# The softmax division of an attention kernel moved from the probability rows to the value products' copy out

## The chip, the cores and the metric

The kernel runs on the 8 cores of one Trainium2 chip as one program with no exchange between cores. The metric is the device time in microseconds of the slowest core, as the median of several executions. PE is TensorE, DVE is VectorE, ACT is ScalarE, POOL is GpSimd and SP is SyncE, which here only issues DMAs. The TensorE clock is shown as a share of its full speed of 2.4 GHz; its other level is one half.

## What is computed

A batch of two sequences of 1024 tokens with 128 features passes a bidirectional state-space layer, and then four transformer layers, each with grouped attention and a mixture of 8 experts:

```python
L, H, NH, NKV, HD, FF, E, K = (4, 128, 16, 4, 64, 256, 8, 2)
scores = jnp.einsum('bhqd,bhkd->bhqk', q, k) / jnp.sqrt(jnp.asarray(HD, x.dtype))
scores = scores + causal_bias
attn = jax.nn.softmax(scores, axis=-1)
out = jnp.einsum('bhqk,bhkd->bhqd', attn, v)
out = out.transpose(0, 2, 1, 3).reshape(b, s, NH * HD)
return out @ wo
```

All is in float32. q and k carry a rotary embedding; the causal bias means that a tile of 128 queries needs only the key tiles up to its own.

## The kernel before

Four cores share a sequence; each computes the first three transformer layers whole and the last for its own 256 tokens. The state-space layer takes the first 140 us or so and isn't touched by the change.

Everything after it runs by one list of **slots**, written out by hand (`POSITIONS`, `QUADS`). Each engine has a loop `for k in range(NS)` over the slots and does in slot k what is due there at its own lag; the engines meet only through semaphores, and each engine, SP too, runs its instructions strictly in the order of the loop. A **unit** is one query head by one tile of 128 queries, with `nk` key tiles. Four units (two pairs of heads of one group) are a **quad**. The attention of a layer has 128 units in 32 quads: the first 64 units have 1 to 4 key tiles (here called narrow), the other 64 have 5 to 8 (wide).

For the unit of slot n:

- PE, slot n: `scores`, L1895, L1897 and L1902, into one or two of four PSUM banks.
- DVE, slot n: `maximum` (L1505), the negated row maximum.
- ACT, slot n: `exponentials` (L1127) into a ring of four buffers `prob`, with the row sum.
- DVE, slot n+1: `probabilities`: a reciprocal of the row sum (L1512) and the division of the whole row, 128 x 128nk (L1516).
- PE, slot n+3: `transposes` (L1918), 128 x 128 each, which wait for the division (`s_p`). ACT copies them out in the same slot (L1111).
- PE, slot n+5, for the last unit of a quad: `times_values` (L1932), the value products of all four units. The result lies transposed: 64 features of each head on the partitions, queries along the free dimension.
- ACT, slot n+6, for the quad: `quad_out` (L1098) copies 128 x 256 from PSUM to `o_t`, from which the output projection (`wo`, L1859) reads.

Beside the units stand side tasks. A rotary **item** (`qk`) makes a block of queries or keys: a product on the PE (L1801 to L1803), a copy on ACT (L1078), four **swap** DMAs of 64 KB that SP issues (L736), products with cosine and sine on the DVE or POOL (L641, L645), their sum on POOL (L901), a rounded high part on ACT or POOL (L1088, L896) and a low part on the DVE (L1491, L1498). An item of slot 63 is one whose product on the PE stands in the 63rd slot after the layer's first unit. SP also issues the loads of weights, each behind a wait for its buffer. The experts' part follows each layer's attention (L1801, L1141, L1528, L1968, L1155, L912).

## Time and profile before

| | |
|---|---|
| median of 3 runs | 1451.91 us (1445.36 to 1492.19) |
| span of the profiled execution, slowest core | 1450.6 us (cores: 1433.5 to 1450.6) |
| PE busy | 1291.2 us, 89% |
| DVE busy | 1080.8 us, 75% |
| ACT busy | 987.9 us, 68% |
| POOL busy | 420.8 us, 29% |
| first maximum of layers 0 to 3 | 157.9, 538.3, 913.7 and 1307.5 us |

The page and the rows below are those of core 6, the slowest. Times in its rows are microseconds from the start of the span. An engine's busy time over the whole span mixes parts with different limits, so the table by stage below is read first; in the chain, a share is that of the time on the path that ended last.

### The profile page before, as it was taken

How to read it: one execution, taken by the hardware profiler on the slowest of the kernel's cores; microseconds unless marked ns; L12 is line 12 of the kernel's file. 1: busy time of each engine (PE TensorE's matmuls, PEld its weight loads, DVE VectorE, ACT ScalarE, POOL GpSimd, SP SyncE). 2: the span in 40 equal slices, each digit the busy share in tenths (PEclk: the TensorE clock that was granted, in tenths of full speed). 3: DMA queues.
4: the chain of work that ended last, by engine and by line, in shares of the span. 5: the costliest groups of instructions: out<-in, count | busy, mean ns of one | idle time of the engine just before them, and what ended most of it. 6: DMA issues, size and time to landing. Idle time of an engine off the chain costs nothing.

```text
span 1450.6 us, 25565 instructions; the slowest of 8 cores (1433.5 to 1450.6 us)
## 1 busy us (share of the span) xinstructions
PE 1291.2 (89%) x8371; PEld 981.5 (68%) x8371; DVE 1080.8 (75%) x2252; ACT 987.9 (68%) x2434; POOL 420.8 (29%) x368
## 2 busy tenths in 40 slices
PE   6896588899999988898999999888899999977996
PEld 3664466677777875666777787666677778865666
DVE  6556899987874588989877557999987773556964
ACT  3453576887875668688787666777878775645764
POOL 6142535210201373332120026453310101354402
PEclk9687799999999999899999999999999999988997
DMA  5000111100101232110010012211100101121100
GB/s 172 1 1 21 47 45 39 39 23 20 27 10 33 56 79 63 43 39 25 19 33 8 25 52 78 65 47 35 39 22 19 30 12 41 52 67 28 45 16 26
DMA packets 36225, 55.86 MB, mean 39 GB/s; under 512 B 7808, under 2 KB 17024, under 8 KB 35584
## 3 DMA queue, kind: packets, MB, share of 16 engines
q1 hardware_dynamic: 36096, 54.23, 13.8%
q8 instruction: 70, 1.15, 0.4%
q14 instruction: 59, 0.48, 0.1%
HBM read 32.05 MB, written 0.13 MB: 22 GB/s over the span
## 4 chain that ended last, share of the span: by engine, by line
PE 57%; DVE 22%; issue 10%; ACT 5%; POOL 4%; DMA 1%; SPq 1%; ACTq 0%; POOLq 0%; DVEq 0%
PE ps_o L1932 11%; PE ps_t L1918 10%; PE ps_s L1895 7%; DVE negmax L1505 5%; PE ps_s L1897 5%; DVE arena L1516 5%; PE ps_t L1968 4%; PE ps_s L1801 3%; PE ps_s L1803 2%; PE ps_s L1802 2%; DVE qs L1498 2%; PE ps_o L1859 2%; DVE arena L641 2%; ACT arena L1127 2%; POOL arena L901 2%
## 5 line engine op out<-in xcount | busy, mean ns | idle before, releaser
L1505 DVE TENSOR_REDUCE negmax<-ps_s 128x1 f32<-128x1024 f32 (+7 forms) x416 | 319.3, 768 | 109.0 <-PE ps_s L1902 106.9
L1127 ACT ACTIVATE arena<-ps_s,negmax 128x1024 f32<-128x1024 f32 (+7 forms) x416 | 317.8, 764 | 113.5 <-DVE negmax L1505 109.2
L1111 ACT ACTIVATE arena<-ps_t 128x512 f32<-128x512 f32 (+3 forms) x624 | 291.2, 507 | 61.0 <-PE ps_t L1918 59.9
L1918 PE MATMUL ps_t<-ident,arena 128*128 128x128 f32 x1920 | 291.2, 281 | 45.1 <-DVE arena L1516 37.4
L1895 PE MATMUL ps_s<-k_hi,qs 128*128 128x512 f32 (+2 forms) x624 | 256.0, 410 | 31.1 <-ACT arena L1127 20.2
L1516 DVE TENSOR_SCALAR arena<-arena,rrow 128x1024 f32<-128x1024 f32 (+7 forms) x416 | 271.1, 652 | 14.7
L1918 PEld LDWEIGHTS ps_t<-ident,arena 128*128 128x128 f32 x1920 | 212.7, 144 | 59.4 <-DVE arena L1516 49.1
L1932 PE MATMUL ps_o<-arena 128*64 128x256 f32 x1920 | 232.4, 387 | 0.0
L645 POOL TENSOR_TENSOR arena<-arena,sin_t 128x512 f32<-128x512 f32 x77 | 106.2, 1380 | 400.9 <-DMA arena<-arena 390.8
L1897 PE MATMUL ps_s<-k_lo,qs 128*128 128x512 f32 (+2 forms) x624 | 218.1, 356 | 0.0
L1895 PEld LDWEIGHTS ps_s<-k_hi,qs 128*128 128x128 f32 x624 | 121.0, 194 | 92.4 <-issue 73.5
L1932 PEld LDWEIGHTS ps_o<-arena 128*64 128x64 f32 x1920 | 129.5, 138 | 73.6 <-issue 16.9
L912 POOL TENSOR_TENSOR x<-x,arena 128x512 f32<-128x512 f32 x48 | 66.1, 1376 | 357.6 <-ACT arena L1155 357.6
L1528 DVE TENSOR_TENSOR arena<-arena,ps_s 128x512 f32<-128x512 f32 (+1 forms) x112 | 72.3, 647 | 112.3 <-ACT arena L1141 111.7
L1897 PEld LDWEIGHTS ps_s<-k_lo,qs 128*128 128x128 f32 x624 | 121.3, 194 | 12.5
L901 POOL TENSOR_TENSOR arena<-arena 128x512 f32<-128x512 f32 (+1 forms) x86 | 115.4, 1342 | 42.8 <-DVE arena L641 19.7
L1801 PE MATMUL ps_s<-h_hi,wg_hi 128*128 128x512 f32 (+1 forms) x224 | 92.3, 412 | 17.8 <-DVE wg_lo L1602 8.8
L1968 PEld LDWEIGHTS ps_t<-arena 128*128 128x128 f32 x832 | 100.9, 192 | 4.1 <-DVE arena L1528 0.2
L1968 PE MATMUL ps_t<-arena 128*128 128x128 f32 x832 | 102.2, 275 | 0.0
L1498 DVE TENSOR_TENSOR qs<-arena,qs 64x512 fp32r<-64x512 f32 (+2 forms) x120 | 85.8, 715 | 15.8 <-POOL arena L901 7.6
L1141 ACT ACTIVATE arena<-ps_s 128x512 f32<-128x512 f32 (+1 forms) x112 | 63.3, 570 | 48.4 <-PE ps_s L1803 48.2
L1155 ACT ACTIVATE arena<-ps_t,comb 128x128 f32<-128x128 f32 x208 | 59.8, 368 | 47.3 <-PE ps_t L1968 47.3
(224 smaller groups left out, 1975.0 us busy)
## 6 DMA issues: line engine op xcount, KB each, us to landing
arena<-arena SPq DMA_DIRECT2D x328, 64.0 KB, 2.0
arena<-w_gate_up SPq DMA_DIRECT2D x56, 256.0 KB, 2.7
wqkv<-w_attn SPq DMA_DIRECT2D x28, 192.0 KB, 2.4
arena<-w_down SPq DMA_DIRECT2D x4, 1024.0 KB, 6.1
wo<-w_o SPq DMA_DIRECT2D x28, 128.0 KB, 2.1
wlay<-w_layer SPq DMA_DIRECT2D x4, 133.0 KB, 4.9
hT<-u_feat SPq DMA_DIRECT2D x2, 256.0 KB, 4.4
x<-u_tok SPq DMA_DIRECT2D x1, 512.0 KB, 7.0
```

The lines of the kernel that those rows point to most:

```text
L901: pool.tensor_tensor(item_of(ra, ev), item_of(ra, ev), item_of(rb, ev), ALU.add).then_inc(s_rs, 1)
L1111: act.activation(prob_t[:, quad, p, hh, k0:k1, :], ps_t[:, ch % 2, 0:(k1 - k0) * P].rearrange("p (k n) -> p k n", n=P), ACT.Copy).then_inc ...
L1127: act.activation(prob[:, n % R_PROB, 0:w], scores_of(n, 0, w), ACT.Exp, bias=negmax[:, n % R_ROW:n % R_ROW + 1], accum_out=rowsum[:, n % R ...
L1498: ins = dve.tensor_tensor(qs[other, b, 2 * p + h, dst], src[own], qs[own, b, 2 * p + h, dst].bitcast(F32), ALU.subtract)
L1505: dve.tensor_reduce(negmax[:, n % R_ROW:n % R_ROW + 1], scores_of(n, 0, UNITS[n][6] * P), AX.X, ALU.max, negate=True).then_inc(s_m, 1)
L1516: dve.tensor_scalar(ap, ap, rrow[:, r:r + 1], None, ALU.mult).then_inc(s_p, 1)
L1801: pe.matmul(dst, w_hi, hi, start=True, stop=False)
L1895: pe.matmul(dst, q, k_hi[:, g, k0 * P:k0 * P + w], start=True, stop=False)
L1897: ins = pe.matmul(dst, q, k_lo[:, g, k0 * P:k0 * P + w], start=False, stop=not last)
L1918: ins = pe.transpose(ps_t[:, ch % 2, k % CT * P:(k % CT + 1) * P], prob[:, n % R_PROB, k * P:(k + 1) * P], ident[:, :])
L1932: ins = pe.matmul(ps_o[hh * HD:(hh + 1) * HD, 0, j % 2 * 2 * P:(j % 2 + 1) * 2 * P].rearrange("p (a n) -> p a n", a=2), v_all[:, kt, g * H ...
L1968: ins = pe.matmul(bank(4 + yi % 2)[:, t * P:(t + 1) * P], a_t[:, yi % 2, fh, t * P:(t + 1) * P], wd[:, e, fh * P:(fh + 1) * P], start=(fh ...
```

## The change

The rows of `prob` stay undivided. The transposes wait for the exponential (`s_e`). Once for each quad the DVE takes the reciprocals of four row sums in one instruction (`row_recips`). SP stores them to a small DRAM tensor `recips` as a row of 128 for each head (`recips_out`, one element at a time, since they come from a column of each partition) in the slot after the quad's last unit, and two slots later loads each row to 64 partitions (`recips_in`, two DMAs). `quad_out` moves from ACT to the front of the same slot on the DVE and becomes a product of the PSUM tile with `r_out`. The tensor `recips` and the tile `r_out` have two places each.

```diff
@@ lags
-LAG_T, LAG_PV, LAG_O, LAG_DOWN = 3, 5, 6, 2
+LAG_T, LAG_ROW, LAG_PV, LAG_O, LAG_DOWN = 3, 3, 5, 6, 2
@@ build
         rrow = sb("rrow", [P, R_ROW])
+        r_out = sb("r_out", [P, 2, 2, P])
-        s_p = sem("s_p")
+        s_row = [sem("s_row0"), sem("s_row1")]
+        s_wide = [sem("s_wide0"), sem("s_wide1")]
@@ -725,7 +727,30 @@
                 load_expert(j)
 
 
+            def recips_out(j):
+
+                sp.wait_ge(s_r, j + 1)
+                if j >= 2:
+                    sp.wait_ge(s_oe, j - 1)
+                col = 4 * j % R_ROW
+                with nc.allow_non_contiguous_dma(reason="a row of each head from a column"):
+                    sp.dma_start(recips[j % 2].rearrange("p h q -> q (p h)"), rrow[:, col:col + 4])\
+                        .then_inc(s_row[j % 2], 16)
+
+            def recips_in(j):
+
+                sp.wait_ge(s_row[j % 2], 16 * (j // 2 + 1))
+                for hh in range(2):
+                    sp.dma_start(r_out[hh * HD:(hh + 1) * HD, j % 2, :, :],
+                                 recips[j % 2, :, hh, :].unsqueeze(0).to_broadcast([HD, 2, P])).then_inc(s_wide[j % 2], 16)
+
             for k in range(NS):
+                u = main_at(k - 1, "unit")
+                if u and UNIT[u] % 4 == 3:
+                    recips_out(UNIT[u] // 4)
+                u = main_at(k - LAG_ROW, "unit")
+                if u and UNIT[u] % 4 == 3:
+                    recips_in(UNIT[u] // 4)
                 ev = side_at(k - 1)
                 if ev and ev[0] == "qk":
                     i, w = ITEM[ev], item_width(ev[3])
@@ -1088,17 +1113,6 @@
                     ins = act.activation(out_piece, piece(item_of(ra, ev)), ACT.Copy)
                 ins.then_inc(s_hi, 1)
 
-            def quad_out(n):
-                j = n // 4
-                ring, col = out_of(n) % 2, UNITS[n][3] % CT * P
-
-                act.wait_ge(s_pv, j + 1)
-                if out_of(n) >= 2:
-                    act.wait_ge(s_side, SIDE[list(WO)[out_of(n) - 2]] + 1)
-                act.activation(o_t[:, ring, :, col:col + P],
-                               ps_o[:, 0, j % 2 * 2 * P:(j % 2 + 1) * 2 * P].rearrange("p (a n) -> p a n", a=2),
-                               ACT.Copy).then_inc(s_oe, 1)
-
             def transposed_out(n):
                 quad, p, hh, nk = n // 4 % 2, UNITS[n][4], UNITS[n][5], UNITS[n][6]
                 for part in range(2 if nk > CT else 1):
@@ -1186,9 +1200,6 @@
                 ins = act.activation(mask_b[:, n * OWN:(n + 1) * OWN], part, ACT.Copy)
             ins.then_inc(s_mask, 1)
             for k in range(NS):
-                u = main_at(k - LAG_O, "unit")
-                if u and UNIT[u] % 4 == 3:
-                    quad_out(UNIT[u])
                 if side_at(k - 1):
                     side_out(side_at(k - 1))
                 if SLOTS[k]["gu_split"] is not None:
@@ -1505,15 +1516,23 @@
                 dve.tensor_reduce(negmax[:, n % R_ROW:n % R_ROW + 1], scores_of(n, 0, UNITS[n][6] * P), AX.X, ALU.max,
                                   negate=True).then_inc(s_m, 1)
 
-            def probabilities(n):
-                r = n % R_ROW
-
-                dve.wait_ge(s_e, n + 1)
-                dve.reciprocal(rrow[:, r:r + 1], rowsum[:, r:r + 1]).then_inc(s_r, 1)
-
-                dve.wait_ge(s_r, n + 1)
-                ap = prob[:, n % R_PROB, 0:UNITS[n][6] * P]
-                dve.tensor_scalar(ap, ap, rrow[:, r:r + 1], None, ALU.mult).then_inc(s_p, 1)
+            def row_recips(j):
+
+                dve.wait_ge(s_e, 4 * j + 4)
+                col = 4 * j % R_ROW
+                dve.reciprocal(rrow[:, col:col + 4], rowsum[:, col:col + 4]).then_inc(s_r, 1)
+
+            def quad_out(n):
+                j = n // 4
+                ring, col = out_of(n) % 2, UNITS[n][3] % CT * P
+
+                dve.wait_ge(s_wide[j % 2], 32 * (j // 2 + 1))
+                dve.wait_ge(s_pv, j + 1)
+                if out_of(n) >= 2:
+                    dve.wait_ge(s_side, SIDE[list(WO)[out_of(n) - 2]] + 1)
+                dve.tensor_tensor(o_t[:, ring, :, col:col + P],
+                                  ps_o[:, 0, j % 2 * 2 * P:(j % 2 + 1) * 2 * P].rearrange("p (a n) -> p a n", a=2),
+                                  r_out[:, j % 2, :, :], ALU.mult).then_inc(s_oe, 1)
 
             def half(m):
                 _, l, c, e, fh = GUS[m]
@@ -1603,6 +1622,9 @@
                                   ALU.subtract).then_inc(s_glo, 1)
 
             for k in range(NS):
+                u = main_at(k - LAG_O, "unit")
+                if u and UNIT[u] % 4 == 3:
+                    quad_out(UNIT[u])
                 if norm_at(k - 1):
                     norm_scale(*norm_at(k - 1))
                 ev = side_at(k - 1)
@@ -1619,8 +1641,9 @@
                     norm_low(ev)
                 for ev in items_at(k, 2):
                     low(ev)
-                if main_at(k - 1, "unit"):
-                    probabilities(UNIT[main_at(k - 1, "unit")])
+                u = main_at(k - 1, "unit")
+                if u and UNIT[u] % 4 == 3:
+                    row_recips(UNIT[u] // 4)
                 ev = side_at(k - 3)
                 if ev and ev[0] == "rt":
                     router_rest(ev)
@@ -1905,7 +1928,7 @@
             def transposes(n):
                 l, nk = UNITS[n][1], UNITS[n][6]
 
-                pe.wait_ge(s_p, n + 1)
+                pe.wait_ge(s_e, n + 1)
                 for part in range(2 if nk > CT else 1):
                     ch = CHUNK[n, part]
                     if ch >= 2:
@@ -2051,7 +2074,8 @@
     nc = bacc.Bacc("TRN2", target_bir_lowering=False, num_devices=CORES)
     aps = {n: nc.dram_tensor(n, v.shape, F32, kind="ExternalInput").ap() for n, v in maps[0].items()}
     out = nc.dram_tensor("out", (P, OT, DM), F32, kind="ExternalOutput").ap()
-    build(nc, out=out, **aps)
+    recips = nc.dram_tensor("recips", (2, 2, 2, P), F32, kind="Internal").ap()
+    build(nc, recips, out=out, **aps)
     r = run_bass_kernel_spmd(nc, maps, core_ids=list(range(CORES)))
 
     each = np.stack([r.results[core]["out"] for core in range(CORES)]).reshape(BATCH, SHARE, P, OT, DM)
```

The order of the instructions on the DVE, at the quad of slots 56 to 59 of layer 1 (`qs` rows: the low part of an item; `ps_s`: scores; `arena` holds `prob` and `o_t`, and the items' buffers). Before:

```order
L1505 TENSOR_REDUCE negmax<-ps_s 128x1 [waits s_s]
L1498 TENSOR_TENSOR qs<-arena,qs 64x512 [waits s_hi]
L1498 TENSOR_TENSOR qs<-arena,qs 64x512
L1512 RECIPROCAL rrow<-rowsum 128x1 [waits s_e]
L1516 TENSOR_SCALAR arena<-arena,rrow 128x128 [waits s_r]
L1505 TENSOR_REDUCE negmax<-ps_s 128x1 [waits s_s]
L1512 RECIPROCAL rrow<-rowsum 128x1 [waits s_e]
L1516 TENSOR_SCALAR arena<-arena,rrow 128x256 [waits s_r]
L1505 TENSOR_REDUCE negmax<-ps_s 128x1 [waits s_s]
L1512 RECIPROCAL rrow<-rowsum 128x1 [waits s_e]
L1516 TENSOR_SCALAR arena<-arena,rrow 128x256 [waits s_r]
L641 TENSOR_TENSOR arena<-arena,cos_t 128x512 [waits s_lo,s_sf]
```

At the same place now, where the line of the maximum is L1516, that of the low part L1509 and that of the cosine L643:

```order
L1516 TENSOR_REDUCE negmax<-ps_s 128x1 [waits s_s] x3
L1509 TENSOR_TENSOR qs<-arena,qs 64x512 [waits s_hi]
L1509 TENSOR_TENSOR qs<-arena,qs 64x512
L1523 RECIPROCAL rrow<-rowsum 128x4 [waits s_e]
L1533 TENSOR_TENSOR arena<-ps_o,r_out 128x2x128 [waits s_side,s_pv,s_wide1]
L1516 TENSOR_REDUCE negmax<-ps_s 128x1 [waits s_s] x2
L643 TENSOR_TENSOR arena<-arena,cos_t 128x512 [waits s_lo,s_sf]
```

The four pairs of reciprocal and division of a quad become one reciprocal behind its last unit; the product of the quad before (L1533) stands ahead of the maximum of slot 61 and waits for value products and loads.

SP's order at slots 60 to 67 of layer 1, the swaps of the items of slots 59, 63 and 66. Before:

```order
L736 DMA arena<-arena 32x512 x3
L736 DMA arena<-arena 32x512 [waits s_sf]
L736 DMA arena<-arena 32x512 x3
L736 DMA arena<-arena 32x512 [waits s_sf]
L736 DMA arena<-arena 32x512 x3
```

Now, with the swaps at L761:

```order
L761 DMA arena<-arena 32x512 x3
L744 DMA r_out<-recips 64x2x128 [waits s_row0]
L744 DMA r_out<-recips 64x2x128
L737 DMA recips<-rrow 128x4x1 [waits s_oe,s_r]
L761 DMA arena<-arena 32x512 [waits s_sf]
L761 DMA arena<-arena 32x512 x3
L744 DMA r_out<-recips 64x2x128 [waits s_row1]
L744 DMA r_out<-recips 64x2x128
L761 DMA arena<-arena 32x512 [waits s_sf]
L761 DMA arena<-arena 32x512 x3
```

A quad's store (L737) stands directly ahead of the swaps of slot 63, and two loads (L744), which wait for their quad's store to land, ahead of each later step.

## Rows read from the trace of the kernel before

**Rows 1.** Busy time of each engine by stage of the program.

```profile
core 6: us, PE busy (x) PEld busy (x) DVE busy (x) ACT busy (x) POOL busy (x), PEclk, DMA share, GB/s
157.00:275.00 118.00, 100.33 (x640) 72.38 (x641) 109.02 (x255) 84.58 (x252) 46.97 (x36) 0.92 0.17 44
538.00:652.00 114.00, 98.96 (x648) 72.03 (x648) 102.98 (x250) 87.85 (x262) 44.59 (x34) 0.94 0.17 47
652.00:823.00 171.00, 161.61 (x1185) 122.80 (x1183) 137.04 (x257) 135.05 (x295) 23.20 (x18) 1.00 0.08 22
823.00:913.00 90.00, 85.20 (x532) 72.62 (x531) 54.48 (x110) 55.51 (x130) 34.79 (x26) 1.00 0.23 63
913.00:1028.00 115.00, 99.66 (x654) 72.38 (x652) 104.51 (x251) 88.19 (x262) 47.17 (x35) 0.94 0.17 47
```

**Rows 2.** The chain by line, 538 to 652, then 652 to 823 us.

```profile
by line: DVE arena L1516 17.0%; DVE negmax L1505 15.9%; issue 8.1%; PE ps_o L1932 6.3%; PE ps_t L1918 6.1%; DVE arena L641 5.5%; DVE qs L1498 4.8%; PE ps_s L1895 3.9%; DVE rrow L1512 3.1%; PE ps_s L1897 3.1%; PE ps_o L1859 2.5%; PE ps_o L18
...
by line: PE ps_o L1932 24.7%; PE ps_t L1918 21.8%; PE ps_s L1895 15.8%; PE ps_s L1897 11.8%; PE ps_o L1859 4.2%; issue 4.0%; ACT arena L1127 3.2%; DVE negmax L1505 3.1%; PE ps_s L1902 2.2%; DVE arena L1516 2.1%; DVE qs L1498 1.4%; PE ps_o L
```

**Rows 3.** Waits in 538 to 652 us: total, times, longest.

```profile
PE ps_t L1918 <- DVE arena L1516: 9.5, 11, 2.7
```

**Rows 4.** DVE groups by shape in 538 to 652 us.

```profile
L1516 DVE TENSOR_SCALAR arena<-arena,rrow 128x384 f32<-128x384 f32 x16 | 10.7, 670 | 0.6
L1512 DVE RECIPROCAL rrow<-rowsum 128x1 f32<-128x1 f32 x66 | 10.2, 155 | 1.0 <-ACT arena L1127 0.6
L1516 DVE TENSOR_SCALAR arena<-arena,rrow 128x512 f32<-128x512 f32 x16 | 10.0, 625 | 0.6
...
L1516 DVE TENSOR_SCALAR arena<-arena,rrow 128x256 f32<-128x256 f32 x16 | 8.1, 507 | 0.6
L1516 DVE TENSOR_SCALAR arena<-arena,rrow 128x128 f32<-128x128 f32 x16 | 7.2, 449 | 0.6
```

**Rows 5.** ACT's copy out (whole span); a DVE product from PSUM (min/median/max).

```profile
L1098 ACT ACTIVATE arena<-ps_o 128x256 f32<-128x256 f32 x104 | 40.2, 387 | 55.2 <-PE ps_o L1932 55.0
...
L1528 DVE TENSOR_TENSOR arena<-arena,ps_s x16: 414/420/423, 1422.3 to 1441.8; 128x256 f32<-128x256 f32 x16
```

**Rows 6.** Timeline of the DVE and of GpSimd (POOL), 593 to 601 us.

```profile
595.52 1.05 DVE L1516 TENSOR_SCALAR arena<-arena,rrow 128x128 f32<-128x128 f32 x1
...
599.83 0.29 DVE L1516 TENSOR_SCALAR arena<-arena,rrow 128x128 f32<-128x128 f32 x1
...
595.21 2.62 POOL L896 TENSOR_TENSOR qs<-arena 64x512 fp32r<-64x512 f32 x2
```

**Rows 7.** Swaps' and output's DMA issues, landing times; packets of queue 1.

```profile
L736 SPq DMA_DIRECT2D arena<-arena x344: 507/591/1900, 140.7 to 1373.8; - x172
...
DMA to landing us min/median/max: 1.7/2.0/3.7
...
DMA to landing us min/median/max: 1.5/1.6/1.6
...
q1 hardware_dynamic: 36096, 54.23, 13.8%
```

**Rows 8.** DVE timeline: reciprocal of a quad's last unit, sixth maximum after.

```profile
566.34 0.15 DVE L1512 RECIPROCAL rrow<-rowsum 128x1 f32<-128x1 f32 x1
...
575.04 0.41 DVE L1505 TENSOR_REDUCE negmax<-ps_s 128x1 f32<-128x256 f32 x1
...
643.62 0.17 DVE L1512 RECIPROCAL rrow<-rowsum 128x1 f32<-128x1 f32 x1
...
648.68 0.96 DVE L1505 TENSOR_REDUCE negmax<-ps_s 128x1 f32<-128x768 f32 x1 [0.21 <-PE ps_s L1902]
```

**Rows 9.** Timeline of ACT and GpSimd (POOL) about the item of slot 63.

```profile
647.12 0.59 ACT L1078 ACTIVATE arena<-ps_o 128x512 f32<-128x512 f32 x1
...
654.48 1.27 ACT L1088 ACTIVATE qs<-arena 64x512 fp32r<-64x512 f32 x2 [0.36 <-POOL arena L901]
...
652.96 1.49 POOL L901 TENSOR_TENSOR arena<-arena 128x512 f32<-128x512 f32 x1
```

2 lines of the change are left out of this document (1 added, 1 removed).

## Prediction

> **What bounds the kernel now.** I read the table by stage first [rows 1]. One attention layer has two parts: 16 quads of narrow units (1 to 4 key tiles) and then 16 quads of wide units (5 to 8). In the narrow part of layer 1 (538 to 652 us) the DVE is busy for 103.0 of 114 us and the PE for 99.0, at a mean clock of 0.94 of full speed; in the wide part (652 to 823) the PE has 161.6 of 171 at full clock and the DVE 137.0. So I looked next at the chain of waits of these two stretches [rows 2]. In the narrow part the division by the row sum (L1516) holds 17.0% of the chain and its reciprocal (L1512) 3.1%, the maximum (L1505) another 15.9%: the DVE sets the pace. In the wide part the four first places are all matmuls and the division has 2.1%. The waits say the same from the PE's side: in the narrow part its transposes waited 9.5 us for L1516 [rows 3]. The experts' part between the layers (823 to 913) has none of this work. Three narrow parts take 118, 114 and 115 us, the wide parts 171 each.
>
> **What the change takes from the DVE.** In the narrow part of layer 1 the division costs 10.7 + 10.0 + 8.1 + 7.2 = 36.0 us and 66 reciprocals 10.2 (two are the next part's) [rows 4]. They are replaced by 16 reciprocals of four columns (one column takes 0.155 us [rows 4]; I take the same for four, since the 128x4 rows are nearly all fixed cost; an upper bound is the 0.28 us of a 128x128 maximum: 2 us more per part) and 16 products on the way out of PSUM. The nearest row to such a product, 128x256 with one operand in PSUM and one in SBUF, takes 0.420 us [rows 5]. So 46.2 go and 2.5 + 6.7 = 9.2 come: the DVE falls from 103 to 66 us in that part. All instructions that go stood between the exponential and the transposes; the transposes now wait for the exponential alone.
>
> Why a division of 128 columns costs 0.45 us in the mean shows in the timeline: alone it takes 0.29 us, but 1.05 at 595.52, while GpSimd runs an operation of its own [rows 6]. So the removed work is dearest where rotary work runs beside it. The Trainium skill (page "SBUF — State Buffer", section "SBUF: two separate sides") says that GpSimd and a VectorE operation in a two-port mode, or with two SBUF inputs, lock one port pair and the loser waits out the other's instruction; by that rule the new product, with one input in PSUM, would never be held, which leaves my 0.420 us as it is and would speak for the upper end of the gain.
>
> **What it takes from ACT.** 104 copies of 0.387 us [rows 5], 6.2 us in each part. ACT has 26 us idle in a narrow part and 36 in a wide one [rows 1], so I cost this at nothing.
>
> **What the moved copy out makes wait.** The product stands on the DVE ahead of the maximum of the sixth unit after its quad, and waits for the quad's value products. The PE runs those in the slot before, ahead of that unit's scores, so the maximum behind it would have waited for a later PE instruction anyway. After them the PE still makes the scores (L1895, L1897, L1902): where the DVE is early, the product fills that time, and where it is late its 0.42 us are in the DVE's sum above. It also waits for the broadcast reciprocals, which is the new risk.
>
> **The new path through DRAM.** From the quad's reciprocal: SP issues a store of 512 separate elements; when it has landed, SP issues two loads; when both have landed the product may start. A swap DMA takes 0.59 us to issue and lands 2.0 us after its issue, a 64 KB store lands after 1.6 [rows 7]. No row shows single elements. Below, the store costs the 1.6 us. Above: queue 1 spent 13.8% of 16 engines' span on 36096 packets [rows 7], 1450.6 x 16 x 0.138 / 36096 = 0.089 us each; 512 elements are 32 for each engine, 2.8 us if each were as slow as that mean packet of 1.5 KB, so 4.4 us. I take 3, since 4 bytes should be nearer to the quick end than 1.5 KB. The path is then the store + 0.6 (second issue) + 2.0: 4.2 to 7.0 us, taken as 5.6.
>
> How long it has: from the reciprocal of a quad's last unit to the maximum of the sixth unit after it. The shortest in layer 1 is 643.62 + 0.17 to 648.68, 4.9 us; a common one 566.34 + 0.15 to 575.04, 8.5 us [rows 8]. Measured so over all 48 quads of the three narrow parts the range is 4.9 to 15.3 with the median 7.7; over the 48 wide ones the least is 11.4. If the narrow part becomes a seventh shorter these distances shrink with it, which is as if the path took 5.6 / 0.86 = 6.5 us at the old pace. Summed over the quads that would be late, that is about 14 us of DVE waiting in all three parts (6.5 us for a path of 6, 20.9 for one of 7). The DVE has 98 - 66 = 32 us to spare in each, so I cost it at nothing. In the wide parts it is never late.
>
> **SP's queue.** It is in order. Each quad adds three issues (1.8 us) and two waits. The store waits for the DVE's reciprocal, the loads for the store. Behind them stand the swaps of the rotary items: the order shows one in each layer (the item of slot 63) directly behind a store. Before, its swap went out when ACT's copy was done, 647.12 + 0.59 = 647.71; now it follows the reciprocal, 648.0, and the store's issue of 0.6: 648.6, 0.9 us later. That item has no slack: its GpSimd sum ends at 654.45 and ACT, which had waited 0.36 us, starts on it at 654.48 [rows 9]. So 0.9 us for each of three layers. Two more items in each narrow part (slots 6 and 59) have about 1.2 us of slack over 7 or 8 slots; with slots of 1.78 us cut by a seventh, 2 us go, so each stops ACT for 1 us. Together 3 us a layer, 9 in all.
>
> **The sum.** What comes next in a narrow part is the PE. Its busy time at full clock: 12% of the 114 us ran at half speed (a mean of 0.94 between 1 and 0.5), 13.7 us, of which 6.8 come back: 99.0 - 6.8 = 92.2. With the idle share that the PE has in a wide part, 9.4 / 171 = 5.5%, the part takes 92.2 / 0.945 = 97.5 us: 16.5 less. Likewise 913 to 1028: (99.7 - 6.9) / 0.945 = 98.2, 16.8 less. The first, by the same rule, (100.3 - 9.4) / 0.945 = 96.2, 21.8 less; I take 15, since it opens with the first items of the first layer at a clock of half speed, for which the division isn't the cause. A check from the other side: the chain gives the division and its reciprocal 20.1% of 114 us, 22.9, as the most that can go. Wide parts: 2.1% of 171 is 3.6 in layer 1 [rows 2], some 9 in the three; I take 6. Last layer: 2. Sum 15 + 16.5 + 16.8 + 6 + 2 = 56; less 9 for the swaps: 47. The profiled execution spans 1450.6 us on its slowest core, 1.3 below the median of 1451.9, so 1450.6 - 47 + 1.3 = **1405 us**, with its own range of 1385 to 1425 (the first part 22 in place of 15, or the PE's idle share 10% in place of 5.5, 5 us in each of three parts).
>
> **Rivals.**
> (a) More comes back, 12 in 100: the whole 20% of three narrow parts, 69 us, and 11 elsewhere, with the swaps' delay hidden: 1452 - 80 = 1372. For it: the held-up divisions [rows 6], and a clock that stays full once the PE has no gaps. Against: the PE's own 92 us.
> (b) The reciprocals come late or the rotary items become the bound, 26 in 100. With a store of 4.4 us the path is 7.0, at the quicker pace 8: over 48 quads 43 us of waiting, at quads with the least distance, where the DVE has no time saved up. If half of that reaches the PE, and GpSimd's chain from copy to sum, 6.7 us for an item [rows 9], takes 1 us more of each of some six items a layer, the gain is 47 - 21 - 6 = 20: 1432. That is within 2%. Nearly the same would show if the chain's share of L1516 were only handed to L1505 and the other DVE work.
> (c) Slower, 10 in 100: the store by single elements. At a landing of 9.4 us the path is 12, and the distances give 200 us of waiting in the narrow parts. The spare 32 us in each take up 96, the gain another 47: 1452 + 57 = 1509. It decides from 143 us of waiting, between a path of 10 (115 us) and 12, so from a landing near 8.3 us; below that (b) holds. SP would stand still for the same time with the swaps behind it. Against it: nothing in the trace takes so long but loads that queue at the start. The Trainium skill (page "DMA: Bandwidth & Descriptors", section "Rules for kernel authors") speaks against this very transfer: a last dimension that is not contiguous becomes one descriptor per element, and the section "Specifications" adds that below 512 bytes the engine reads, modifies and writes. By that rule the store is at the upper end or beyond it, which is (b) or (c); no row here has such a store, so it has no number.
> (d) The division stays somewhere, or nothing moves, 2 in 100: by the order the 416 divisions are gone, so this is only the case that the PE's own time hides them all, 1450.
>
> **How the numbers follow.** Forecast 50 in 100; (a) 12, (b) 26, (c) 10, (d) 2. The range takes (a) and (b): 1370 to 1450, which leaves out (c) and a little on both sides. Within 2%, which is about what a measurement of this kernel can tell from no change, means 1423 to 1481: (b), (d) and a small end of the forecast, 0.28; slower is (c), 0.10; faster the rest, 0.62.
>
> **What the profile after would show.** The DVE near 66 us in a narrow part, and each narrow part near 98 us with the PE's clock above 0.97; maxima that wait for PE scores rather than run back to back; the transposes' waits for the division gone and not replaced by waits for ACT; the wide parts at 168 to 171. The product on the DVE near 0.42 us with no idle time before it that a DMA ends; the store landing in 2 to 4.4 us. ACT's waits for GpSimd's sum a little longer. Wrong it would be if the product waits for its loads in most narrow quads (then (b) or (c)), if SP spends its time waiting for the store, or if the PE keeps its idle time in the narrow parts for another reason, with the DVE idle too.

## The result, and the profile after

| | before | changed kernel |
|---|---|---|
| median of 4 runs | 1448.6 us | 2713.6 us (2708.4 to 2740.4) |
| span of the profiled execution, slowest core | 1450.6 us | 2713.4 us (cores: 2611.6 to 2713.4) |
| mean granted TensorE clock, that core | 0.95 | 0.75 |

The ratio is 1.881 (95% interval 1.873 to 1.890): the changed kernel takes almost twice the time, where 1405 us were forecast and the one rival on the slower side had 1509. In some executions of any of these kernels the cores of one die run at a lower clock and the time is some per cent longer; ratios and intervals are taken from the others, called undisturbed below, and medians from all.

The page of the changed kernel (core 0) gives the cause in a few lines: the head, the packets of queue 1, the chain by engine and by line, and the group of the product. The first line of numbers is busy time, share and instructions of each engine.

```profile
span 2713.4 us, 25251 instructions; the slowest of 8 cores (2611.6 to 2713.4 us)
...
PE 1483.4 (55%) x8363; PEld 1122.0 (41%) x8371; DVE 838.5 (31%) x1628; ACT 961.3 (35%) x2330; POOL 413.8 (15%) x368
...
q1 hardware_dynamic: 120960, 68.10, 19.8%
...
DMA 49%; issue 24%; PE 11%; SPq 6%; DVE 4%; POOL 4%; ACT 1%; POOLq 0%; ACTq 0%; DVEq 0%
DMA recips<-rrow 42%; DMA r_out<-recips 6%; SPq L744 3%; SPq L761 2%; PE ps_t L1991 2%; POOL arena L926 2%; POOL arena L647 1%; PE ps_s L1824 1%; DMA arena<-arena 1%; PE ps_s L1826 1%; PE ps_s L1825 1%; DVE arena L1253 1%; PE ps_t L1774 1%; DVE qs L1509 1%; PE ps_t L1941 1%
...
L1533 DVE TENSOR_TENSOR arena<-ps_o,r_out 128x256 f32<-128x256 f32 x104 | 44.1, 424 | 1306.7 <-DMA r_out<-recips 1306.7
```

No engine is busy for more than 55% of the span. The store of the reciprocals (`recips<-rrow`), which moves 2 KB 104 times, holds 42% of the chain; the DVE stood idle for 1306.7 us in front of its 104 products, all of it for their loads. On queue 1, 36096 packets [rows 7] have become 120960, of which 104 x 512 = 53248 are the stored elements.

By stage, for comparison with [rows 1], layer 1's narrow part, its wide part and the experts behind it:

```profile
core 0: us, PE busy (x) PEld busy (x) DVE busy (x) ACT busy (x) POOL busy (x), PEclk, DMA share, GB/s
918.00:1233.00 315.00, 115.51 (x620) 81.05 (x619) 65.81 (x143) 79.70 (x238) 40.63 (x31) 0.67 0.15 22
1233.00:1577.00 344.00, 204.44 (x1203) 156.44 (x1202) 100.10 (x168) 132.81 (x282) 26.05 (x20) 0.76 0.19 18
1577.00:1687.00 110.00, 93.71 (x547) 78.87 (x547) 55.77 (x114) 58.29 (x135) 35.87 (x27) 0.92 0.23 55
```

The narrow part went from 114 to 315 us, the wide one from 171 to 344, the experts' from 90 to 110. The DVE is busy for 65.8 us in the narrow part, as forecast (66): what was to be removed was removed. The PE's 115.5 us for work that took 99.0 are the clock, 0.67 in place of 0.94: it stood idle before it fell. The two parts cost almost the same although the wide one has nearly twice the PE work, so what sets their time goes by quad: 315 / 16 = 19.7 us and 344 / 16 = 21.5.

The chain of that narrow part, and the waits in it (total, times, longest):

```profile
by line: DMA recips<-rrow 63.4%; issue 26.0%; SPq L761 4.3%; SPq L744 4.2%; POOL arena L926 1.4%; POOL arena L647 1.4%; DMA r_out<-recips 0.9%; DMA arena<-arena 0.6%; ACT arena L1169 0.6%; POOL x L937 0.5%; SPq L705 0.4%; SPq L709 0.3%; ACT
```

```profile
DVE arena L1533 <- DMA r_out<-recips: 228.8, 14, 19.3
ACT arena L1141 <- DVE negmax L1516: 204.5, 15, 18.2
POOL arena L647 <- DMA arena<-arena: 171.5, 8, 42.2
```

The DVE waits for the loads, ACT's exponential for the maximum (L1516) that is queued behind the product, and GpSimd's sine product (L647) for swaps that are queued on SP behind the store. Over the whole span these are 1306.7, 999.0 and 1311.7 us (the last was 410.6 us in the kernel before), and SP's own wait at L744 is the largest of all:

```profile
SPq L744 <- DMA recips<-rrow: 1626.8, 99, 29.4
```

The timeline of SP shows one quad after the other (start us, us, what), and that of the DVE shows the product with its wait in brackets:

```profile
1011.80 0.52 SPq L737 DMA_DIRECT2D recips<-rrow  x1
1031.04 1.29 SPq L744 DMA_DIRECT2D r_out<-recips  x2
...
1033.54 0.38 SPq L737 DMA_DIRECT2D recips<-rrow  x1
1053.63 1.24 SPq L744 DMA_DIRECT2D r_out<-recips  x2
1054.91 2.50 SPq L761 DMA_DIRECT2D arena<-arena  x4
```

```profile
1035.04 0.42 DVE L1533 TENSOR_TENSOR arena<-ps_o,r_out 128x256 f32<-128x256 f32 x1 [15.14 <-DMA r_out<-recips]
...
1037.97 0.18 DVE L1523 RECIPROCAL rrow<-rowsum 128x4 f32<-128x4 f32 x1
1057.45 0.42 DVE L1533 TENSOR_TENSOR arena<-ps_o,r_out 128x256 f32<-128x256 f32 x1 [19.30 <-DMA r_out<-recips]
```

From a store's issue to the first load's are 19.2 and 20.1 us; over the 104 quads the least is 8.8, the median 18.1, the most 30.5. So 18 us needn't be the price of a store alone: over all eight cores the quickest took 8.4 us, still nearly twice the forecast's upper bound of 4.4. How much of the rest comes from the loads and swaps beside it, or from the same stores of the other seven cores, was not tried. Four swaps (L761), whose data ACT had copied out by 1037.3 us, go out at 1054.9, after the loads. Since the next store can't be issued before the loads of the last, one store's landing is the period of the kernel.

### The profile page after: what moved, and what is told of

Its sections match the earlier page's. It is cut to its first block, busy times and chain, and to the rows that moved or that the text cites. A ratio compares the mean times of both kernels' runs of the same rounds, so it can differ in the third digit from the quotient of the medians.

```text
span 2713.4 us, 25251 instructions; the slowest of 8 cores (2611.6 to 2713.4 us)
## 1 busy us (share of the span) xinstructions
PE 1483.4 (55%) x8363; PEld 1122.0 (41%) x8371; DVE 838.5 (31%) x1628; ACT 961.3 (35%) x2330; POOL 413.8 (15%) x368
## 3 DMA queue, kind: packets, MB, share of 16 engines
q1 hardware_dynamic: 120960, 68.10, 19.8%
## 4 chain that ended last, share of the span: by engine, by line
DMA 49%; issue 24%; PE 11%; SPq 6%; DVE 4%; POOL 4%; ACT 1%; POOLq 0%; ACTq 0%; DVEq 0%
DMA recips<-rrow 42%; DMA r_out<-recips 6%; SPq L744 3%; SPq L761 2%; PE ps_t L1991 2%; POOL arena L926 2%; POOL arena L647 1%; PE ps_s L1824 1%; DMA arena<-arena 1%; PE ps_s L1826 1%; PE ps_s L1825 1%; DVE arena L1253 1%; PE ps_t L1774 1%; DVE qs L1509 1%; PE ps_t L1941 1%
## 5 line engine op out<-in xcount | busy, mean ns | idle before, releaser
L1141 ACT ACTIVATE arena<-ps_s,negmax 128x1024 f32<-128x1024 f32 (+7 forms) x416 | 315.6, 759 | 1000.9 <-DVE negmax L1516 999.0
L1941 PE MATMUL ps_t<-ident,arena 128*128 128x128 f32 x1920 | 345.6, 318 | 431.4 <-ACT arena L1125 424.6
L1918 PE MATMUL ps_s<-k_hi,qs 128*128 128x512 f32 (+2 forms) x624 | 302.4, 485 | 450.3 <-ACT arena L1141 406.0
L1533 DVE TENSOR_TENSOR arena<-ps_o,r_out 128x256 f32<-128x256 f32 x104 | 44.1, 424 | 1306.7 <-DMA r_out<-recips 1306.7
L1941 PEld LDWEIGHTS ps_t<-ident,arena 128*128 128x128 f32 x1920 | 260.9, 168 | 441.6 <-ACT arena L1141 387.4
L1918 PEld LDWEIGHTS ps_s<-k_hi,qs 128*128 128x128 f32 x624 | 147.9, 237 | 525.3 <-issue 463.9
L1516 DVE TENSOR_REDUCE negmax<-ps_s 128x1 f32<-128x1024 f32 (+7 forms) x416 | 308.5, 766 | 179.7 <-PE ps_s L1925 166.8
L647 POOL TENSOR_TENSOR arena<-arena,sin_t 128x512 f32<-128x512 f32 x77 | 102.6, 1332 | 1356.7 <-DMA arena<-arena 1257.6
L1955 PE MATMUL ps_o<-arena 128*64 128x256 f32 x1920 | 269.4, 432 | 21.8 <-issue 21.8
L1920 PE MATMUL ps_s<-k_lo,qs 128*128 128x512 f32 (+2 forms) x624 | 255.4, 413 | 0.0
L1920 PEld LDWEIGHTS ps_s<-k_lo,qs 128*128 128x128 f32 x624 | 149.3, 239 | 16.9
L1882 PE MATMUL ps_o<-wo,arena 128*128 128x128 f32 x416 | 75.0, 354 | 138.3 <-DVE arena L1533 138.3
L1882 PEld LDWEIGHTS ps_o<-wo,arena 128*128 128x128 f32 x416 | 70.7, 264 | 141.8 <-issue 141.8
L1509 DVE TENSOR_TENSOR qs<-arena,qs 64x512 fp32r<-64x512 f32 (+2 forms) x120 | 86.0, 717 | 70.6 <-ACT qs L1113 67.3
L1547 DVE TENSOR_TENSOR arena<-arena,ps_s 128x512 f32<-128x512 f32 (+1 forms) x112 | 71.7, 646 | 101.6 <-ACT arena L1155 89.2
```

The costliest lines, as they stand in the source:

```text
L647: return engine.tensor_tensor(item_of(rb, ev), item_of(rb, ev), item_table(ev, sin_own, sin_t), ALU.mult)
L1141: act.activation(prob[:, n % R_PROB, 0:w], scores_of(n, 0, w), ACT.Exp, bias=negmax[:, n % R_ROW:n % R_ROW + 1], accum_out=rowsum[:, n % R ...
L1516: dve.tensor_reduce(negmax[:, n % R_ROW:n % R_ROW + 1], scores_of(n, 0, UNITS[n][6] * P), AX.X, ALU.max, negate=True).then_inc(s_m, 1)
L1882: ins = pe.matmul(side_bank[:, t * P:(t + 1) * P], o_t[:, n % 2, p, t * P:(t + 1) * P], wo[:, n % 2, p, :], start=(p == 0), stop=(p == 1))
L1918: pe.matmul(dst, q, k_hi[:, g, k0 * P:k0 * P + w], start=True, stop=False)
L1920: ins = pe.matmul(dst, q, k_lo[:, g, k0 * P:k0 * P + w], start=False, stop=not last)
```

## The experiments

The theory at this point (T1): the store of 512 neighbouring single elements is slow to land, and everything else follows from SP's queue and the product's wait. The rivals: the loads or the path as such are too long (T2); the element traffic holds up the queue, whoever waits for it (T3); the product and its place cost time without any DMA (T4).

### What the edit is worth without its path: steady and diag_dve

**steady** multiplies by a constant tile, with no DMA:

```diff
-                u = main_at(k - 1, "unit")
-                if u and UNIT[u] % 4 == 3:
-                    recips_out(UNIT[u] // 4)
...
-                dve.wait_ge(s_wide[j % 2], 32 * (j // 2 + 1))
+                dve.wait_ge(s_cstep, 12)
```

> No DMA for the reciprocals at all: the product on the DVE takes a tile filled once with 1/64 (the softmax is scaled by 1/64 in place of its row sum; the reciprocals are still taken and not used). This is the part of the change that my sum priced at 56 us, without the new path and without the 9 us for the swaps: by the sum 1395, range 1375 to 1415. If the PE keeps its idle time in the narrow parts for another reason, it is 1430 to 1450.

Measured: 1400.1 us, ratio 0.967 (0.958 to 0.976), which is 48 us less than before. T4 falls. Layer 1's narrow and wide part (core 5, columns as above):

```profile
534.00:633.00 99.00, 93.49 (x655) 67.95 (x655) 74.42 (x147) 81.39 (x238) 44.12 (x33) 0.98 0.16 43
633.00:802.00 169.00, 164.08 (x1205) 125.20 (x1203) 94.51 (x159) 125.51 (x275) 16.89 (x14) 1.00 0.08 22
```

The narrow part takes 99 us with the PE busy for 93.5 at a clock of 0.98; the prediction had worked out 97.5, 92.2 and over 0.97. Measured from a layer's first maximum to its 65th (narrow) and from there to its last (wide), each part as the median over the 8 cores, the three narrow parts took 327.6 us before and 288.9 here (38.7 less, forecast 15 + 16.5 + 16.8 = 48.3), the three wide ones 515.9 and 507.0 (8.9 less, forecast 6), the last layer's attention 94.4 and 86.9 (7.5 less, forecast 2): 55 us together for the 56 of the sum. The times of the slowest cores fell by 48, with an interval of 35 to 62.

**diag_dve** keeps the division ahead of the transposes in another form: the DVE scales the identity by the reciprocal (128 columns, whatever the unit's width), and the transposes become products with it. Nothing crosses DRAM.

```diff
+                dve.tensor_scalar(diag_r[:, n % R_PROB, :], ident[:, :], rrow[:, r:r + 1], None, ALU.mult)\
...
-                        ins = pe.transpose(ps_t[:, ch % 2, k % CT * P:(k % CT + 1) * P],
-                                           prob[:, n % R_PROB, k * P:(k + 1) * P], ident[:, :])
+                        ins = pe.matmul(ps_t[:, ch % 2, k % CT * P:(k % CT + 1) * P],
+                                        prob[:, n % R_PROB, k * P:(k + 1) * P], diag_r[:, n % R_PROB, :],
```

> The kernel before with one edit: the row of probabilities is not divided; the DVE scales a 128x128 identity by the unit's reciprocal, and the transposes become matmuls of the probability tile with that diagonal, which divide on the way. By the rows of before a scaled 128 columns cost 0.29 us alone, so the DVE's division falls from 36 to about 19 us in a narrow part and from 44 to 19 in a wide one. If a float32 matmul of 128 columns takes the PE no longer than a transpose (0.11 us apart in both kinds of rows of before), the kernel gains about 8 us in each narrow part and 3 in each wide: 1415 to 1425. If it takes the PE longer, 1920 of them by 0.05 us are 100 us and the kernel is slower, near 1550.

Measured: 1574.5 us, ratio 1.087 (1.080 to 1.094). It doesn't bear on the store, for a reason that its PE group shows (busy us, mean ns; the wait behind it), first of this kernel, then of the one before:

```profile
L1921 PE MATMUL ps_t<-diag_r,arena 128*128 128x128 f32 x3840 | 521.1, 282 | 15.9 <-DVE diag_r L1518 10.0 <-ACT arena L1156 5.2
```

```profile
L1918 PE MATMUL ps_t<-ident,arena 128*128 128x128 f32 x1920 | 291.2, 281 | 45.1 <-DVE arena L1516 37.4 <-ACT arena L1155 5.0 <-ACT arena L1127 0.8
```

A float32 matmul is executed twice (3840 for 1920), a float32 transpose once: 230 us of PE work more.

### What of the store is slow: unwaited, runs16, one_column, runs8

**unwaited** issues the same element stores, each into a place of its own, but nobody waits for them; the loads read a steady tensor:

```diff
-                    sp.dma_start(recips[j % 2].rearrange("p h q -> q (p h)"), rrow[:, col:col + 4])\
+                    sp.dma_start(recips[j].rearrange("p h q -> q (p h)"), rrow[:, col:col + 4])\
...
-                sp.wait_ge(s_row[j % 2], 16 * (j // 2 + 1))
+                sp.wait_ge(s_r, j + 1)
```

> The store by single elements is issued as in the changed kernel, each quad to a place of its own, but nothing waits for it until the end: the loads read another small tensor, filled once with 1/64, and wait only for the reciprocal (so the softmax is scaled by 1/64 in place of its row sum). If the loss is the wait for the store's landing, the time is 1400 to 1440. If the elements' traffic holds up the other DMAs (loads, swaps) on the same queue, which stay in order behind it, the time stays over 2000. If the loss were in SP's issues and its place in the order, also over 2000.

Measured: 1918.7 and 1933.8 us in the two undisturbed runs (four runs: 1918.7 to 2121.6). So SP's wait is only a part of it, and T3 holds beside T1. Its waits:

```profile
POOL arena L648 <- DMA arena<-arena: 849.4, 69, 59.1
DVE arena L1541 <- DMA r_out<-steady: 455.2, 64, 24.6
```

The loads wait for no store, and the product starts a median 14.7 us after their issue; in the kernel spread below, the same distance is 8.0 us and the product's waits for the same loads sum to 59.9 us, not 455.2. GpSimd waits 849.4 us for the swaps, which have nothing to do with any of this; in the kernel before it was 410.6. So what is issued behind the elements is held up, although nothing waits for them. Whether this happens at the issue or after it isn't separated: SP too stood longer at some issues (two loads at 915.96 us took it 9.96 us, for 1.3 as a rule). The Trainium skill (page "DMA: Bandwidth & Descriptors", section "Back-pressure in remote DMA") says that stalled writes also stall the other queues of the engine that issues them. That is said of transfers between cores; here stores, loads and swaps share one queue, so this run is no test of it.

**runs16** stores each partition's four reciprocals as one run of 16 bytes:

```diff
-                    sp.dma_start(recips[j % 2].rearrange("p h q -> q (p h)"), rrow[:, col:col + 4])\
+                    sp.dma_start(recips[j % 2].rearrange("p h q -> (p h q)").rearrange("(q c) -> q c", c=4), rrow[:, col:col + 4])\
```

> The changed kernel, but each partition's four reciprocals are stored as one run of 16 bytes, 128 pieces in place of 512 (so a head's row holds the values in another order, and the attention is divided by wrong row sums; all instructions, waits and sizes are kept). In the changed kernel SP waited 1626.8 us in 99 waits for the store to land. If the store is slow by the number of its separate pieces, it lands in about 18/4 = 4 to 5 us and the kernel comes to 1430 to 1480. If only single elements of 4 bytes are slow, it lands in about 2 us and the kernel comes near my forecast, 1400 to 1425. If any small write to DRAM is slow (a fixed receipt of some 16 us), nothing changes: 2700.

Measured: 1459.3 us, ratio 1.006 (1.002 to 1.010). The same 2 KB in 128 pieces land in 2.3 us, and 1254 us are gone: nearly the whole loss comes from how the store writes. But it isn't the forecast's 1405. The loads take 3.6 us, for the 2.0 of the forecast, and the DVE still waits 90.1 us for them.

**one_column** stores one reciprocal of each partition, 128 neighbouring elements in a single row of 512 bytes, which both loads then read for all four heads:

```diff
+                    sp.dma_start(recips[j % 2, 0, 0, :].rearrange("(q c) -> q c", c=1), rrow[:, col:col + 1])\
```

> The changed kernel, but the store writes only the first of the four reciprocals of a partition: 128 single elements of 4 bytes into one row of 512 bytes; both loads read that row for all four heads (so three heads of four are scaled by another head's sums). The 16-byte store had 128 pieces too and landed in 2.3 us. If the cost goes by the number of pieces, this one lands in 2 to 3 us and the time is that of the 16-byte kernel, 1440 to 1470. If it goes by the single element of 4 bytes, each element costs what it cost in the changed kernel: 18/4 = 4.5 us to land, and 1480 to 1600. If it is the row that many engines write at once, it lands as late as the full store and the time is over 2000.

Measured: 2913.9 us (2887.3 and 2940.4), no better than 512 elements. The time isn't set by their number. DMA issues from its page (count, KB each, median us from issue to landing):

```profile
arena<-arena SPq DMA_DIRECT2D x328, 64.0 KB, 12.7
...
r_out<-recips SPq DMA_DIRECT2D x208, 64.0 KB, 13.9
...
recips<-rrow SPq DMA_DIRECT2D x104, 0.5 KB, 20.4
```

A quarter of the elements in a quarter of the room takes 20.4 us, and a swap beside it 12.7 where it took 2.0 before [rows 7]. The loads differ from those of the changed kernel here, as all of them read one row; what share of the 20.4 and 12.7 us is theirs wasn't separated.

**runs8** stores pairs, 256 runs of 8 bytes:

```diff
+                    sp.dma_start(recips[j % 2].rearrange("p h q -> p (h q)").rearrange("p (q h) -> q p h", h=2),
+                                 rrow[:, col:col + 4].rearrange("q (p h) -> q p h", h=2))\
```

> The changed kernel with runs of 8 bytes: 256 pieces to a store (the heads' values lie in another order, so the scaling is by wrong sums). By the number of pieces alone, between 2.3 us (128) and some 18 us (512): about 6 us to land and 1550 to 1700. By the single element alone: 2.5 us and 1440 to 1480.

Measured: 1701.9 us, ratio 1.171 (1.159 to 1.184). The store lands in 6.1 us, the loads in 6.5, swaps in 3.7. By the prediction's rival (c) a landing of 8.3 us was the point of no gain; here 6.1 already lose 17%, with swaps and loads slowed beside it.

### Small pieces, or small pieces side by side: spread and spread64

**spread** stores the same 512 single elements, but each 512 bytes from the next; the loads read a steady tensor, with all waits kept. **spread64** is the same at a distance of 64 bytes (16 elements in place of P in the last dimension).

```diff
-                    sp.dma_start(recips[j % 2].rearrange("p h q -> q (p h)"), rrow[:, col:col + 4])\
+                    sp.dma_start(recips[j % 2, :, :, :, 0].rearrange("p h q -> q (p h)"), rrow[:, col:col + 4])\
...
+    recips = nc.dram_tensor("recips", (2, 2, 2, P, P), F32, kind="Internal").ap()
```

> The changed kernel's store with its 512 single elements, each 512 bytes from the next in place of side by side, in four rows; the loads wait for it but read another small tensor filled with 1/64 (so the softmax is scaled by 1/64). If the store is slow because neighbouring elements fall into the same short stretch of memory and each write has to wait for the one before, it now lands in 3 to 5 us and the time is under 1500. If each element costs its time wherever it goes, it lands after some 18 us again and the time is 2600 to 2800.

> As the run with 512 bytes between the elements (which landed in 2.1 us and came to 1431.5 us), but with 64 bytes between them, so eight elements share a stretch of 512 bytes and none a stretch of 64 (scaling by 1/64 from another tensor again). If writes get in each other's way only within 64 bytes, the store lands in 2 to 3 us and the time is 1420 to 1445. If the stretch that matters is 512 bytes, 8 writes to each of 64 stretches at 18/128 = 0.14 us each is 1.1 us more: 3 to 4 us and 1440 to 1480. Over 10 us to land would mean that the spacing itself was not what helped.

Measured: 1431.5 us, ratio 0.982 (0.976 to 0.989), and 1433.5 us, ratio 0.988 (0.981 to 0.996). Both intervals lie below 1, so both are a little faster than the kernel before, by less than 2.5%. With the store, the waits and the loads all in place, T2 falls: with a quick store the path as such doesn't make the kernel slower. The page's DMA issues of spread, then of spread64:

```profile
r_out<-steady SPq DMA_DIRECT2D x208, 64.0 KB, 2.7
...
recips<-rrow SPq DMA_DIRECT2D x104, 2.0 KB, 2.1
```

```profile
r_out<-steady SPq DMA_DIRECT2D x208, 64.0 KB, 2.8
...
recips<-rrow SPq DMA_DIRECT2D x104, 2.0 KB, 2.3
```

With 512 descriptors of 4 bytes, as many as in the changed kernel, the store lands in 2.1 us. So T1 is made sharper: it is neither the number of elements nor their size, but that they lie side by side. (That the loads read another tensor doesn't explain it, as they do so in unwaited too.) By the number of separate writes into each 64 bytes the landings are 2.3 us for 1, 2.3 for 4 (runs16), 6.1 for 8 (runs8), and 18 to 20 for 16 (the changed kernel's median from issue to the loads, one_column). These tell that a distance of 64 bytes is enough. They don't tell how long the stretch is in which writes meet: 16 or 32 bytes would order the four cases in the same way, since 16-byte runs are quick side by side. By what mechanism they meet is open.

### Versions that compute everything: runs_fix, act_div, pe_wide

**runs_fix** keeps the quick store of runs16 and repairs the order on the way back: each load takes the interleaved 2 KB whole, the second shifted by one element, and the product reads every second one.

```diff
+                    sp.dma_start(r_out[hh * HD:(hh + 1) * HD, 0:4 * P - hh],
+                                 recips[j % 2, hh:4 * P].unsqueeze(0).to_broadcast([HD, 4 * P - hh]))\
+                        .then_inc(s_wide[j % 2], 16)
...
+                                  r_out[:, :].rearrange("p (n a h) -> p a n h", a=2, h=2)[:, :, :, 0], ALU.mult).then_inc(s_oe, 1)
```

> A repair that computes the whole thing: the store writes each partition's four reciprocals as one run of 16 bytes, each load brings the whole 2 KB to 64 partitions (the second one shifted by one element, so that one access pattern picks both halves' heads), and the product reads every fourth element. The tile is one place in place of two. The 16-byte kernel had its loads of 512-byte pieces land after 3.6 us; if these were slow by their 128 pieces each, 64 pieces of 2 KB land in 2.0 to 2.5 us as the swaps do, the path is about 5 us as I had forecast, and the time is 1405 to 1425. If the loads stay at 3.6 us or above, or the wait is for the issues on SP's queue, it stays at 1440 to 1460.

Measured: 1520.2 us, ratio 1.047 (1.043 to 1.050); the expectation missed. The store lands in 2.7 us, the loads of 128 KB in 4.7 and 5.5, and the product costs 607 ns in place of 424. The DVE waits 146.3 us for the loads. The room for only one quad's reciprocals was part of this edit, so how much of it is the loads' size wasn't separated.

**act_div** divides ahead of the transposes as before, but gives the units of one or two key tiles to ACT:

```diff
+                act.wait_ge(s_r, n + 1)
+                ap = prob[:, n % R_PROB, 0:UNITS[n][6] * P]
+                act.activation(ap, ap, ACT.Copy, scale=rrow[:, r:r + 1]).then_inc(s_pa, 1)
```

> The kernel before with one edit: units of one or two key tiles (96 in the three first layers) have their row divided by ACT in place of the DVE, by a copy with the reciprocal as scale. It computes the whole thing. If what the DVE does in the narrow parts is the bound, as the run without the division showed (48 us less in all), 15 of its 36 us leave the DVE in each narrow part, and with them the divisions that GpSimd holds up; ACT takes 11 us more of 26 idle. Forecast 6 us less for each narrow part: 1430, range 1420 to 1450.

Measured: 1451.7 us, ratio 1.002 (0.998 to 1.006); missed as well. Layer 1's narrow part (core 3):

```profile
538.00:652.00 114.00, 100.94 (x665) 71.70 (x663) 93.09 (x224) 98.11 (x296) 45.27 (x33) 0.96 0.17 48
```

The DVE is relieved from 103.0 to 93.1 us and the part takes 114 all the same: ACT has gone from 87.9 to 98.1. Work shared between two engines that are both near full and hand to each other in order bought nothing; that it is ACT's new wait for the reciprocal is argued, not shown.

**pe_wide** broadcasts without DRAM. The PE multiplies the reciprocal column, repeated 64 times by a zero step, with the identity: four small matmuls per quad into the free half of the value products' bank, one copy by ACT to `r_out`, then the DVE's product as in the changed kernel.

```diff
+                        ins = pe.matmul(ps_o[hh * HD:(hh + 1) * HD, 0, (2 + p) * P:(3 + p) * P],
+                                        rrow[:, col:col + 1].to_broadcast([P, HD]), ident[:, :], start=True, stop=True)
...
+                act.activation(r_out[:, j % 2, :, :], ps_o[:, 0, 2 * P:4 * P].rearrange("p (a n) -> p a n", a=2),
+                               ACT.Copy).then_inc(s_wide, 1)
```

> The change without DRAM: the reciprocals of a quad are spread over 64 partitions each by four small matmuls (a zero-stride column of the reciprocals as weights, the identity as moving tensor) into the second half of the value products' bank, which ACT copies to the same tile; the DVE multiplies as in the changed kernel. It computes the whole thing. The run without DMAs and with a constant tile gave 1400. Added here: 832 passes of 128 columns for the PE, at the 0.07 us that each of 1920 more such passes cost in the kernel with the diagonal (126 us over 1920), 54 us if all are on the path, 27 if the pairs for the two halves of the partitions run side by side as the value products do. ACT has its 0.39 us a quad back. Forecast 1430, range 1415 to 1455.

Measured: 1429.0 us, ratio 0.984 (0.979 to 0.990), as expected. It computes the reference and is quicker than both kernels, by 1.6% (1.0 to 2.1) and by 47%. Its added groups on the PE and ACT:

```profile
L1942 PE MATMUL ps_o<-ident,rrow 128*64 128x128 f32 x832 | 68.3, 285 | 8.4 <-issue 5.6 <-DVE rrow L1511 2.8
```

```profile
L1111 ACT ACTIVATE r_out<-ps_o 128x256 f32<-128x256 f32 x104 | 41.6, 400 | 0.0
```

Again each float32 matmul is executed twice (832 for 416). Against steady this costs back 13.5 us in the three wide parts (520.5 and 507.0, medians over cores), and 21 in the three narrow ones (310.1 and 288.9). Without the division the PE is the bound there too, as layer 1's narrow part shows (core 5, columns as above):

```profile
523.00:626.00 103.00, 97.23 (x736) 69.34 (x735) 71.69 (x144) 83.38 (x251) 42.60 (x33) 0.98 0.18 49
```

The PE is busy for 97.2 of 103 us, and the DVE for 71.7.

### The terms of the sum: queue_only, spread_again, spread_lag7

**queue_only** lets SP do all of spread's work (each pair of loads also waits for the pair two quads before), but the product takes a constant and doesn't wait for the loads. Against steady it shows SP's queue, against spread the late reciprocals.

```diff
-                dve.wait_ge(s_wide[j % 2], 32 * (j // 2 + 1))
+                dve.wait_ge(s_cstep, 13)
...
-                                  r_out[:, j % 2, :, :], ALU.mult).then_inc(s_oe, 1)
+                                  same[:, 0:1].unsqueeze(2).to_broadcast([P, 2, P]), ALU.mult).then_inc(s_oe, 1)
```

> The spread kernel (store of single elements 512 bytes apart, both loads behind it) with one difference: the DVE's product takes a constant column of 1/64 and doesn't wait for the loads. SP issues and waits for all it did. With no DMAs the time was 1400, with them and the wait 1431. My sum gave 9 us to SP's queue (swaps behind the store) and nothing to late reciprocals. If that split holds and only SP's queue costs, this comes to 1425 to 1435. If the 31 us are the product's wait for late loads, it comes to 1400 to 1410.

> The spread kernel once more, beside the two above on the same chip, for an interval: 1425 to 1437.

Measured: 1407.9 us, ratio 0.972 (0.968 to 0.975); **spread_again**, on the same chip, 1424.3, ratio 0.985 (0.981 to 0.988). Steady to queue_only is 0.0051 of 1448, 7 us: the swaps behind the stores and loads, forecast at 9. The part sums say 12 (three narrow parts 294.1 and 288.9, three wide 513.5 and 507.0), and steady's interval alone is 13 us to each side, so it is 7 to 12 with a wide margin. So it is the second case of the expectation that came, 1400 to 1410: the queue costs little and the lateness more. Queue_only to spread_again is 1424.3 - 1407.9 = 16 us, and by the ratios 19, to spread 15: the reciprocals that come late, which the prediction took for covered. By part it is all in the narrow ones, 314.6 against 294.1 us, 20.5. That makes 15 to 21.

**spread_lag7** lets the product of the first three layers come one slot later:

```diff
+                for lag in (LAG_O + 1, LAG_O):
+                    u = main_at(k - lag, "unit")
+                    if u and UNIT[u] % 4 == 3 and (lag == LAG_O) == (u[1] == LAST):
+                        quad_out(UNIT[u])
```

> The spread kernel with the product one slot later in the first three layers (the seventh slot after the quad's last unit in place of the sixth), which gives the path through DRAM 1.6 us more. If late loads are what costs, most of the 25 us that the narrow parts lost against the kernel without DMAs come back: 1408 to 1420. If it is SP's queue, nothing changes: 1428 to 1435. A rival: the value products of the next quad and the output projection wait for the later product, which would show as new waits of the PE and 1435 or more.

Its two undisturbed runs took 1417.9 and 1418.7 us, within what was expected and below all four of spread_again (1419.4 to 1429.4), but there was no measured ratio. The parts of the profiled execution, as medians over the cores, say where it comes from: the narrow ones fall from 314.6 to 304.5 us and the wide ones rise from 510.1 to 514.4. So one slot more buys back about half of the 20.5 us in the narrow parts, and 4 us are lost in the wide ones; that these are value products waiting longer for their bank is argued, not shown. That is one execution, not a measured gain.

## Why the prediction was wrong, point by point

**The step that failed** is the store's price, in "The new path through DRAM": "512 elements are 32 for each engine, 2.8 us if each were as slow as that mean packet ... I take 3". The bounds of 1.6 and 4.4 us came from packets that each fill memory of their own; the store landed after some 18. The upper bound was no bound, as no row of the trace has small writes side by side. With elements 64 or 512 bytes apart the landing is 2.3 or 2.1 us, so for the store that the estimate in truth describes it was right.

**The path.** Spread_again's shortest distance from reciprocal to product is 5.3 us, for the 5.6 that the prediction took. The near match is in part luck: the store was quicker (2.1 us for 3) and the loads slower (2.7 for 2.0). Loads that read what was just stored took 3.6 us (runs16), and there the path has 2.3 + 0.6 + 3.6 = 6.5 us. In the changed kernel the shortest distance is 18.9 and the median 34.4.

**Rival (c)** named the place and the mechanism that did occur, at 10 in 100 and with a landing of 9.4 us. Its working counted the waits by the distances of the narrow parts alone. At a landing of 18 us the DVE waited before 98 of its 104 products, the wide ones too, and the time is about one store per quad. Medians over the cores: narrow parts 327.6 to 937.7 us, wide 515.9 to 1013.6, experts' parts 304.1 to 349.4, last attention 94.4 to 166.6, together 1225 us. Its point of turning, 8.3 us, was too late: runs8 with 6.1 us stands at 1.171. What it left out is the finding of unwaited, that the elements also hold up the loads and swaps.

The Trainium skill (page "DMA: Bandwidth & Descriptors", section "Rules for kernel authors") warns of one descriptor per element, and the prediction set it at a tenth because no row gave it a number. The rule pointed at the right transfer. But spread has as many elements, equally small, and is faster than the kernel before. Here the measurement decides: in this case their number wasn't the cost, their lying side by side was.

**The gross gain**, 56 us, held as a sum (55 in steady by the cores' medians, 48 by the slowest cores), with the narrow parts worth less (38.7 for 48.3) and the wide ones and the last layer more (16.4 for 8). That the sum came out is thus in part luck. The narrow part's DVE was forecast to fall from 103 to 66 us. It fell to 65.8 in the changed kernel, where the DVE stands still for most of the time, but to 74.4 in steady. Of these 8 us some 3 are a different mix of work in the stretch: 5 more of maxima of six and seven key tiles (8.1 us for 2.9), 2.6 more for the low part of the keys (four instructions of 1333 ns for three of 885, so operations are still held up as in [rows 6]), and 4 to 5 less of other work. The other 5 to 6 are an error of the subtraction: the records of neighbouring DVE instructions overlap. In the narrow part before, all groups add up to 115 us while the engine is busy for 103, and in steady to 81 for 74. So taking the division's and reciprocals' 46.2 us whole from the busy time took too much.

**Single durations** were right: the product 0.424 us for 0.42 (26 of the 104 in steady began while GpSimd was at work, and none took over 0.426, so none was held up, as the prediction expected), the reciprocal of four columns 0.175 for at most 0.28, and ACT's copies cost nothing to lose.

**SP's queue**: 7 to 12 us for 9, within what the runs can tell.

**Late reciprocals** are the second term that failed: costed at nothing since the DVE had 32 us to spare in each narrow part; they cost 15 to 21. The spare time is there, but not at the quads that are late: the DVE can't run ahead of scores that aren't made yet, so an engine's idle sum doesn't cover a wait in its queue. This is rival (b)'s mechanism, and its size there was 21. With a quick store the change would thus not have reached the forecast of 1405. Spread and spread_again stand near 1427 us, a gain of under 2%, but their loads read a tensor that is never rewritten. Runs16, whose loads read what was just stored, stands at 1459.3 us with a ratio of 1.006, no gain at all.

## What to carry to other kernels

A transfer that scatters small elements side by side in DRAM has a price that no larger transfer's row can bound: write 16 bytes or more at once, or leave gaps; 64 bytes were enough here. Where such a transfer stands on an in-order queue, cost each thing queued behind it, as its landing becomes the period of the whole loop. A broadcast across partitions was cheaper here when kept on the chip, by small matmuls and one copy (1429.0 us), than in the version through DRAM that computes everything (1520.2); where the PE is the bound, as it was in all parts once the division was gone, count their time in full. The idle sum of an engine covers a wait only at the place where the wait is.
